# Step-size products of a selective-scan layer spread over the stage before it, with its first loads and clears ahead of them

### What is the reference?

```python
h = tok(x, embed_weight)                                  # 64 x 256 tokens, 68 values
h = h + attention(layernorm(h))
h = h + moe_ffn(layernorm(h))                             # two experts for each row, gates
h = h + mamba(layernorm(h), W_in, conv_w, conv_b, A_log, dt_bias, D, norm_w, W_out)
h = h + tri_mlp(layernorm(h))
# within mamba:
dt = softplus(z_seq @ W_in[-NHEADS:].T + dt_bias)         # the step sizes, 4 heads
A = -exp(A_log)
A_disc = A * dt                                           # decay of the scan
```

### What was edited?

TensorE's combine loop is written out: after the turn of tile k, the products of the sequences whose rows lie in tiles already copied to `xT` are made, and only the last ones follow the last tile. ScalarE makes exp(A_log) in the routing, not after the combine. SyncE's first loads of `rows_r` and GpSimd's clear of `cz` wait for the last turn in place of the step sizes; the casts of `later` and `upper` are made at the program's start. TensorE waits for the step sizes only ahead of the first products that read `dt_all`, in the written-out steps.

```diff
@@ sync
                 if valid(0):
-                    sp.wait_ge(S["s_dt"], 1)
                     wait_past(sp, "k_hg", k - 3)
                     sp.dma_start(rows_r[:, r:r + 1, :].bitcast(F32), ...)
...
-            sp.wait_ge(S["s_dt"], 1)
+            sp.wait_ge(S["g_tx"], NTILE)
             rolling(sp, sequence_sp, B, 4, 2)
@@ gpsimd
+            pool.wait_ge(S["const_ok"], 3)
+            g.tensor_copy(later_r[:, :], later[:, :]).then_inc(S["cut_ok"], 1)
+            g.tensor_copy(upper_r[:, :], upper[:, :]).then_inc(S["cut_ok"], 1)
             pool.wait_ge(S["ld_w1"], 16)
...
-            pool.wait_ge(S["s_dt"], 1)
             for q in range(4):
                 pool.wait_ge(S[f"row_st{q}"], ROWS_STORED[q])
+            pool.wait_ge(S["g_tx"], NTILE)
             pool.wait_ge(S["ld_rout"], 16 * N_ROUT)
             g.memset(cz, 0.0).then_inc(S["zero_ok"], 1)
-            g.tensor_copy(later_r[:, :], later[:, :])
-            g.tensor_copy(upper_r[:, :], upper[:, :]).then_inc(S["zero_ok"], 1)
@@ tensor
-            def combine_pe(m, r, valid):
-                k = 4 * m + r
-                if valid(2):
-                    pe.wait_ge(S["g_x"], k - 1)
-                    wait_past(pe, "g_cx", k - 3)
-                    t.transpose(bank[r % 2][:, 0:P], x2[:, r % 2, :], ident[:, :]).then_inc(S["g_tx"], 1)
-
-            rolling(pe, combine_pe, NTILE, 4, 2)
-
-            pe.wait_ge(S["g_cx"], NTILE)
-            for b in range(B):
-                last = mm(bank[4][0:V, b * H:(b + 1) * H], xT[:, b * V:(b + 1) * V], windt_T[:, :], start=True, stop=True)
+            b = 0
+            for k in range(NTILE + 1):
+                if k < NTILE:
+                    pe.wait_ge(S["g_x"], k + 1)
+                    wait_past(pe, "g_cx", k - 1)
+                    t.transpose(bank[k % 2][:, 0:P], x2[:, k % 2, :], ident[:, :]).then_inc(S["g_tx"], 1)
+                ready = k - 1 if k < NTILE else NTILE
+                if ready >= 1 and b < B and (b + 1) * V <= ready * P:
+                    pe.wait_ge(S["g_cx"], ready)
+                    pe.wait_ge(S["n_sum"], NX)
+                    while b < B and (b + 1) * V <= ready * P:
+                        last = mm(bank[4][0:V, b * H:(b + 1) * H], xT[:, b * V:(b + 1) * V], windt_T[:, :], start=True, stop=True)
+                        b += 1
             last.then_inc(S["s_raw"], 1)
...
                     mm(P_BC[:, 0:T], rows_r[:, q, D:2 * D], hot_r[:, q, :], start=False, stop=True)
+                    if isinstance(m, int):
+                        pe.wait_ge(S["s_dt"], 1)
                     for c in range(CH):
                         last = mm(P_BC[:, T + P + c * ND:T + P + (c + 1) * ND], hot_r[:, q, c * P:(c + 1) * P],
...
-            pe.wait_ge(S["zero_ok"], 5)
+            pe.wait_ge(S["zero_ok"], 4)
+            pe.wait_ge(S["cut_ok"], 2)
             rolling(pe, step, B, 4, 5, 2)
@@ scalar
             a.activation(gexp[:, :], gdiff[:, :], ACT.Exp).then_inc(S["r_ge"], 1)
+            act.wait_ge(S["ld_rout"], 16 * N_ROUT)
+            a.activation(a_neg[:, :], alog_bc[:, :], ACT.Exp).then_inc(S["s_l"], 1)
...
             rolling(act, combine_act, NTILE, 4, 3)
-
-
-            act.wait_ge(S["ld_rout"], 16 * N_ROUT)
-            a.activation(a_neg[:, :], alog_bc[:, :], ACT.Exp).then_inc(S["s_l"], 1)
@@ vector
-            dve.wait_ge(S["zero_ok"], 5)
+            dve.wait_ge(S["zero_ok"], 4)
             rolling(dve, step, B, 4, 5, 2)
```

More of the change, by code:

```diff
@@ L296, in lm_tower @@
         fin = take([P, 4, TD, D])
-        names = """ld_att ld_w1 w1_cut ld_ffn ld_rout ld_h const_ok zero_ok tok_ld tok_r tok_b tok_used dchain e_var
+        names = """cut_ok ld_att ld_w1 w1_cut ld_ffn ld_rout ld_h const_ok zero_ok tok_ld tok_r tok_b tok_used dchain e_var
             e_sd e_ln e_pe e_cp e_tanh e_exp e_cnt e_cnta e_den e_rden w_tr w_trc at_w at_num at_h at_c at_sq at_ss at_sd at_rs at_x at_t at_s r_lg r_gd r_ge row_st0 row_st1 x_mask x_cnt x_hot x_hit x_hotu x_slot ring0 ring1 ring2
```

### What did one profiled run look like?

How to read it: one execution, slowest core, us unless ns; L and a number is a source line. 1 busy time by engine, 2 the same in 40 slices (tenths; PEclk the granted TensorE clock), 3 DMA queues, 4 the chain that set the end, 5 groups by cost and what they waited for, 6 DMA issues and landing times. The chain is left out here.

```text
span 1152.4 us, 27412 instructions
## 1 busy us (share of the span) xinstructions
PE 963.0 (84%) x6319; PEld 835.9 (73%) x6319; DVE 966.6 (84%) x2670; ACT 657.4 (57%) x1886; POOL 841.4 (73%) x1179
## 2 busy tenths in 40 slices
PE   7593579999511258999999999999999999995987
PEld 4253479999500057998999999999999999984665
DVE  7887737777577727999999999999999999997997
ACT  6451046555322216777777777777777777773444
POOL 5470157777377607999999999999999999994443
PEclk9999999999855559999999999999999999997999
DMA  8121099999534400000000000000000000000333
GB/s 230 35 86 36 34 334 327 328 345 312 182 113 129 132 15 15 20 19 18 18 20 18 18 18 18 18 18 18 18 18 18 18 18 18 18 15 3 87 96 109
DMA packets 85745, 95.31 MB, mean 83 GB/s; under 512 B 9346, under 2 KB 70700, under 8 KB 85708
## 3 DMA queue, kind: packets, MB, share of 16 engines
q1 hardware_dynamic: 80908, 85.05, 22.8%
q0 software_dynamic: 4800, 9.84, 3.7%
HBM read 25.37 MB, written 24.90 MB: 44 GB/s over the span
## 5 line engine op out<-in xcount | busy, mean ns | idle before, releaser
L1463 DVE SCALAR_TENSOR_TENSOR late<-bank,tap_col,late 128x255 f32<-128x255 f32 (+2 forms) x384 | 154.9, 474 | 0.0
L519 POOL DMA_INDIRECT early<-xd,slot_row x82 | 78.7, 960 | 69.3 <-DVE slot_row L1317 50.6
L1453 DVE SCALAR_TENSOR_TENSOR late<-bank,tap_col,late 128x255 f32<-128x255 f32 (+2 forms) x192 | 92.1, 480 | 13.3 <-ACT late L1107 8.7
L519 POOL DMA_INDIRECT early<-yd,pos_u x68 | 64.4, 947 | 30.4 <-issue 14.6
L600 POOL TENSOR_TENSOR late<-late 128x512 f32<-128x512 f32 x64 | 81.7, 1276 | 5.5 <-DVE late L1501 3.9
L772 PE MATMUL bank<-ident,early 128*128 128x128 f32 x34 | 15.6, 460 | 80.8 <-ACT xT L1046 66.2
L1023 ACT ACTIVATE early<-bank,up_w 128x256 f32<-128x256 f32 x164 | 68.7, 474 | 20.0 <-PE bank L737 20.0
L747 PE MATMUL bank<-down_w,early 128*128 128x128 f32 x656 | 80.1, 276 | 0.0
L642 POOL TENSOR_TENSOR late<-arena,trib_bc 128x512 f32<-128x512 f32 x32 | 42.2, 1322 | 51.8 <-DVE late L1550 48.2
L747 PEld LDWEIGHTS bank<-down_w,early 128*128 128x128 f32 x656 | 77.0, 193 | 0.0
L612 POOL TENSOR_TENSOR late<-late 128x512 f32<-128x512 f32 x64 | 66.7, 1043 | 8.1 <-DVE late L1430 5.1
(11 more groups left out here) (293 smaller groups left out, 3449.2 us busy)
## 6 DMA issues: line engine op xcount, KB each, us to landing
up_w<-arena SPq DMA_DIRECT2D x41, 514.0 KB
down_w<-arena SPq DMA_DIRECT2D x41, 448.0 KB, 4.4
out<-late SPq DMA_DIRECT2D x32, 256.0 KB, 2.3
rows_r<-sd SPq DMA_DIRECT2D x64, 102.0 KB
yd<-early SPq DMA_DIRECT2D x41, 128.0 KB, 4.0
sd<-up_w SPq DMA_DIRECT2D x34, 128.0 KB
late<-late SPq DMA_DIRECT2D x64, 64.0 KB, 1.9
hd<-down_w SPq DMA_DIRECT2D x16, 136.0 KB
```

The lines of the kernel that those rows point to most:

```text
L519: g.indirect_dma_start(out=dst, out_offset=None, in_=src, in_offset=bass.IndirectOffsetOnAxis(ap=rows, axis=0)).then_inc(S[sem], 16)
L1453: v.scalar_tensor_tensor(out=acc[:, s, 2, j:T], in0=P_BC[:, 0:T - j], scalar=tap_col[:, 2, TAPS - 1 - j:TAPS - j], in1=acc[:, s, 2, j:T], ...
L1463: v.scalar_tensor_tensor(out=acc[:, s, n, j:T], in0=P_X[:, n * T:(n + 1) * T - j], scalar=tap_col[:, n, TAPS - 1 - j:TAPS - j], in1=acc[:, ...
```

### What were the times without the change?

| | us |
|---|---|
| median of three runs | 1151.42 (1149.4 to 1151.46) |
| the profiled execution | 1154.21 |
| its span | 1152.4 |
| PE busy | 963.0 (84%) |
| DVE busy | 966.6 (84%) |
| ACT busy | 657.4 (57%) |
| POOL busy | 841.4 (73%) |

### What happened to the run time?

The edit saved 1.5% of the run time.

The changed kernel takes 1132.87 us (median of four runs, 1132.49 to 1136.05) against 1150.41 us before (four runs): ratio 0.9849, 95% interval 0.9829 to 0.9869, 17.5 us faster. The profiled execution took 1136.05 us, its span is 1134.3 us, 18.1 us under the span of the profiled execution before.

A forecast was written before the change was run, and what follows sets the result against it. The prediction saw a chain of stages with no engine working ahead. Products in gaps, 13.7 us, and early loads, 4.0 us, sum to 17.7 us, less 0.7 us for table load and clock: 1134.4 us, range 1131.5 to 1139.

The forecast's parts named there:

- Products in the gaps: Combine: 60 of 64 products fit TensorE's gaps, four stay at the end, about 1 us; step-size chain starts 13.7 us earlier.
- Loads and clears ahead: Hand-over: first row loads and clears land near 410 us, before the step sizes at 413.6, taking 4.0 us off the path.
- The exponential: Ahead of the step-size chain: the 1.28 us exponential table load should hide behind products and VectorE's first steps.
- The clock: Sequence part's start: still at the half clock, its grant may rise a little later after the start than before.
- The 0.7 us set aside: Allowance for what the table load and the sequence part's late clock rise could give back: 0.7 us.
- only a delay of more than 0.5 us in every tile would spoil the gain: Combine: products delaying each of 34 tiles cost 18.7 us against 17.7 saved, 1152.4 us; chance of slower 0.015.
- To the end: Sequence loop: it stays as it is, so the gain should reach the kernel's end.

### Why the prediction held

**The main cause.** The change took 17.7 us off the hand-over from the combine to the sequence part: from the last turn (TensorE's transpose of the last tile) to the first product that reads the step sizes it was 29.21 us before (402.14 to 431.35) and 11.51 us after (402.35 to 413.86). The products are 13.6 us of it and the row loads 4.1 us. With all 64 products put back behind the last tile the hand-over was 25.12 us and the kernel took 1147.42 us instead of 1132.87; with the row loads alone made to wait for the step sizes it was 15.59 us and the kernel took 1137.06. The two terms sum to 17.7 us, what the traces differ by. The times of the same two kernels lie 14.5 and 4.2 us above the changed one, 1.2 us more together than the 17.5 us that the whole change gave; why is open.

**The forecast time.** The forecast was 1134.4 us, in a range of 1131.5 to 1139; measured were 1132.87 us. It was counted down from 1151.42 us, while the kernel before took 1150.41 us beside the changed one, so 17.0 us of gain were forecast and 17.5 measured. That it fits to 0.5 us is partly luck as well: in the two traces the turns of the combine took 1.24 us longer than before, which was in no term, and the first turn came 1.03 us earlier, which nothing in the change explains.

**Products in the gaps.** It was said that about two products a tile fit between the turns, behind waits that are there anyway, and that four stay at the end. That held: TensorE's busy time rose from 3.68 to 6.12 us in 20 us of combine, and it still idles 1.5 us before a turn. The saving of this term was put at 13.7 us. From the last turn to the chain of the step sizes it was 15.58 us before and 1.97 after, 13.61 us less. Two errors of size nearly cancel in it. The last block took 1.63 us where about 1 was counted, since two products due in the last gap are made in it too; but with these two, which do not need the last tile, it began 0.24 us behind the last turn and not 0.80 us as before.

**Loads and clears ahead.** It was said that the rows land near 410 us, before the step sizes at 413.6 us, and that 4.0 us go off the path. Their first reader ran at 408.18 us, the step sizes were there at 413.81, and the first product followed after 0.05 us. The loads are the term; the clear matters only once they are early. With the clear alone waiting for the step sizes the hand-over was 13.36 us, 1.9 more (memset 0.52, copy 0.40, then the row products), and the kernel took 1134.64 us, 1.8 more.

**The exponential.** It was said that the table load, now ahead of the chain, hides behind the products and VectorE's first steps. It did: the load ended at 404.40 us, and the exponential waited for VectorE until 405.56. The forecast took for granted that nothing else of ScalarE stands ahead of the chain. With the exponential of A_log put back behind the combine the chain started 0.5 us later, seen in the trace and too small for a single time. In the kernel before, that exponential ran at 404.20 us beside the products and held nothing up; moving it is no gain by itself, but keeps the chain behind the now short block of products from waiting for it.

**The clock.** The sequence part was expected to lose a little by starting at the half clock. It started there (0.50), and the clock rose later than before: in the kernel before the mean grant of one us was 0.81 from 4.0 us behind the first step-size product on, in the changed kernel 0.50 until 6.0 us behind it and 0.74 in the next. The second step did not depend on it. It came 7.26 us behind the first against 7.09 before, and over all kernels this distance goes by something else: 7.09 us in the three traces with row products directly ahead of the first step-size product (before, loads put back, clear put back), where that pair of instructions takes 0.43 us, and 7.25 or 7.26 in the four others, where it takes 0.59 or 0.60, while the rise lay anywhere from about 4 to 6.5 us behind. A later step is longer where the grant falls back to 0.50. That is in two traces: with the clear put back the third step came 8.88 us behind the second, with the products put back 8.33, and 7.94 us in the five others. The changed kernel's trace has no such fall. The 0.7 us set aside was for the clock and the table load together; neither took it on the hand-over or at the second step.

**What was not counted.** It was said that only a delay of more than 0.5 us in every tile would spoil the gain, 1152.4 us. That is refuted: with each product between the turns made twice the kernel took 1136.16 us, with the same 2.27 us pace of the last tiles. But one tile was delayed. The turns took 83.7 to 84.5 us in the four traces with single products in the gaps and 83.3 us in the two without. Each of the four has one interval between turns of 3.63 to 3.98 us, where about 2.5 is usual, and in each VectorE waited there for gathered rows, shortly after a 0.02 MB transfer on the queue q8 instruction. The two without products in the gaps have this transfer only behind the last turn (at 411 and 405 us) and no such interval; the one with each product twice has two of both. So about 1.2 to 1.5 us of the gain is lost at one tile. Making the products twice lengthens only TensorE's program, and with it the whole run has 15 such transfers instead of 14, so they probably fetch that program. That such a transfer is what holds the gather back is argued from six cases in seven traces, and no run tests it alone. Twice the products cost 3.3 us: 1.0 at the second such place, 0.6 at the last two tiles, the rest open.

**To the end.** It was said that the sequence loop passes the gain on. From the first step-size product to the end it was 721.1 us before and 720.4 after. The traces of the edited kernels, whose code of that part is the same but for the start, lie between 718.3 and 719.0 us, so differences of this size between single traces say nothing on the change. One of them can be placed: the kernel before has its next q8 instruction transfer at 449 us, TensorE then waited 1.77 us for a transfer of `late`, and the fourth step came 10.34 us behind the third against 9.40.

### What carries over to other kernels?

Small work that needs only finished parts of a loop's result belongs in the gaps of that loop, if the engine idles there for longer than the work takes and its waits are already met; what stays on the path is the share of the last pass. Split a stage's start by what each operation truly reads: a load that needs only stored rows should not wait for a chain computed beside it. And price each part by the one wait that ends last, since a second wait that ran beside it (here the clear, 1.9 us beside 4.1) appears once the first is gone. Look at the longest interval of the loop as well as at the usual one: here the usual one stayed, and a single one of 3.98 us took 1.5 us back.

### What did the runs show of the hardware?

The granted clock did not rise during the block of products. In the kernel with the products behind the last tile, windows say (us from the start; length; busy us and instructions of PE, PEld, DVE, ACT and POOL; granted clock, DMA share, GB/s):

```profile
402.00:414.00 12.00, 12.00 (x108) 12.00 (x107) 0.00 (x0) 0.00 (x0) 0.53 (x1) 0.50 0.07 19
...
428.00:430.00 2.00, 1.86 (x7) 1.20 (x6) 0.78 (x2) 1.98 (x4) 0.33 (x1) 0.86 0.00 0
430.00:432.00 2.00, 0.63 (x5) 0.66 (x6) 1.96 (x6) 1.58 (x4) 0.00 (x0) 0.99 0.01 4
432.00:434.00 2.00, 1.81 (x7) 1.09 (x7) 2.00 (x5) 1.54 (x4) 1.46 (x3) 0.50 0.00 0
```

TensorE was busy all 12 us with products of four columns and stayed at 0.50, which is 1.2 GHz. The grant was 0.86 and 0.99 in the windows from 428 us on, some 4 us into the sequence part with its 256- and 512-column products. It then fell back to 0.50, after 2 us with 0.63 us of work, until about 435 us; the third step of that kernel came 8.33 us behind the second, where the changed kernel needed 7.94. The same fall is in the trace with the clear of `cz` put back (0.50 from 422.6 to 424.6 us, third step 8.88 us behind the second). The block of products itself ran at the lower level to its end, so moving it gave up no higher clock. The Trainium skill, "TensorE: Matmul & The Clock Gate", section "Part 1: The HAM clock gate (the "warmup" mystery)", says that the default state is throttled and that activity releases the throttle. The rise in the sequence part, behind a grant of 0.50 since the combine, agrees; in the 14.67 us of products no release is seen.

An instruction transfer can be looked for in the profile's DMA summary of a short window. In the changed kernel it is the line `q8 instruction: 1, 0.02, 8.3%` (transfers, MB, share of the 16 DMA engines) for 379 to 380 us, and the gathered rows that VectorE next needed came 1.5 us late.
